# A transformer block and an expert adapter on one core: score stacks without pads, K split ahead of Q, batch 0's stacks read in two pieces

## The chip, the core and the metric

The kernel runs on one NeuronCore of a Trainium2 chip. TensorE (PE) multiplies matrices and transposes, VectorE (DVE) and ScalarE (ACT) work element by element, GpSimd (POOL) helps, and SyncE (SP) issues nearly all transfers. The engines run their own instruction lists and meet at semaphores. The metric is the device time of one launch in microseconds (us); lower is better.

## What is computed

Eight batches of 256 tokens with 128 features pass two layers. The first is attention with a bias per head and a mask, then a feed-forward part; the second is an adapter whose 32 x 32 matrix is picked per batch out of 16 experts.

```python
# layer 1, B=8, S=256, D=128, 16 heads of 8
emb = silu(sin_emb(timestep)) @ W_ada + b_ada
scale, shift = split(emb[:, None, :], 2, axis=-1)
x = ln(src) * (1 + scale) + shift
q, k, v = (heads(x @ W + b) for W, b in ((Wq, bq), (Wk, bk), (Wv, bv)))
scores = einsum('bhqd,bhkd->bhqk', q / sqrt(8), k) + attention_bias
scores = where(src_mask, -inf, scores)
ctx = merge(softmax(scores) @ v)
x = x + (ctx @ Wo + bo)
h = ln(x) * g2 + beta2
x = x + gelu2(h @ W1 + b1) @ W2 + b2          # gelu2(u) = u * sigmoid(1.702 u)
# layer 2, A=32
hidden = gelu(x @ down_W.T + down_b)
hidden = hidden @ expert_W[idx].T + expert_b[idx] + domain_emb[idx]
out = ln(hidden @ up_W.T + up_b + x) * ln_gamma + ln_beta
```

The attention bias is the large input: 8 x 16 x 256 x 256 numbers, 33.5 MB.

## The kernel before

Batch by batch, head by head: for each head TensorE writes mask and scores into one PSUM bank (lines 867 and 870), VectorE adds the bias that SP has read into the ring `F` and takes the row maximum (line 642), subtracts it (line 654), TensorE transposes the result, ScalarE takes the exponential (line 420), and every four heads TensorE multiplies with V. The rest of a batch's work (the feed-forward part of an earlier batch, the projections of the next) hangs on the heads as slots: each engine has a `table` that says after which head which step of which batch runs. Nothing is scheduled by a planner; the order of each engine is the order in which the code is written.

**Scores from stacks.** Q and K are float32, the score matmuls are bfloat16. Each of Q and K is split into three bfloat16 parts that sum to it: part 1 is ScalarE's rounded copy (line 410), then a rest, part 2 rounded from it, part 3 the rest of that. For batch 0 VectorE does the split (lines 593 to 601, Q then K, 3 operations each); for later batches GpSimd takes the rest (line 326) and part 3 (line 332), VectorE part 2 (line 739, in the slot after head 5). SP writes the parts to DRAM (`qparts_dram`, once; `kparts_dram`, three times, line 270) and reads them back as stacks: 3 x 3 x 8 = 72 rows in which every part of Q faces every part of K. A stack holds all 16 heads, 8 KB a row; Q's comes as three reads of 24 rows (line 276), K's as one of 72 rows (line 281). There are two buffers of each, used in turn. Rows 72 to 127 hold zeros that GpSimd sets at the start (line 306, from row 64 on), since the matmul at line 870 contracts over 128 rows.

**The start.** SP reads, in order: time steps, columns, x of batch 0, weights, identity, mask, the first bias group (four heads, 1 MB), x of the other seven batches, rows, domain numbers, the expert table. VectorE computes the time embedding (lines 533 to 560), the statistics and z1 of batch 0, then splits Q and K, then the domain chain (lines 614 to 620), the statistics of the other 14 tiles (lines 525 and 528), their inverse roots, and z1 of batch 1 (line 569), before its first score (line 642). TensorE projects Q (847) and K (848), then the expert weights (984 to 987), then the scores. The first score of a batch waits for the whole stacks (`q_in`, `k_in`).

Of the kernel before, what the change touches and what calls it, by code (L numbers as in the profile page):

```python
# [5 lines left out]
def cond_seq_kernel(nc, x, tstep, fside, domain, mask, wts, cols, rows, down, up, expert,  # L6
# [18 lines left out]
    P = 128  # L25
# [26 lines left out]
    with ctx:  # L52
# [90 lines left out]

        def turned_ctx_banks(c):

            return SB if c == B - 1 else (MB, MC)
# [3 lines left out]
            t_in dom_in ones_set pads_set stack_pads_set  # L150
# [71 lines left out]
        def _(sp):  # L222
# [30 lines left out]
            sp.dma_start(dom_i[:, :], domain.rearrange("(o b) -> o b", o=1).to_broadcast([A + 1, B])  # L253
                         ).then_inc(sm["dom_in"], 16)
            sp.dma_start(expert_sb, expert).then_inc(sm["expert_in"], 16)

            for b in range(B):
                if b >= 1:
                    load_mask(b)
                    load_bias(b, 0)  # L260
                else:
                    sp.wait_ge(sm["stack_pads_set"], 1)
# [11 lines left out]
                sp.wait_ge(parts_out[0], 16 * (b + 1))  # L274
                for j in range(NPARTS):
                    sp.dma_start(qstack[j * NPARTS * HD:(j + 1) * NPARTS * HD, b % 2, :, :]
                                 .rearrange("p h s -> p (h s)"),
                                 qparts_dram[b % 2].rearrange("i d h s -> (i d) (h s)")
                                 ).then_inc(q_in[b % 2], 16)
                sp.wait_ge(parts_out[1], 16 * NPARTS * (b + 1))  # L280
                sp.dma_start(kstack[0:KROWS, b % 2, :, :].rearrange("p h s -> p (h s)"),
                             kparts_dram[b % 2].rearrange("j i d h s -> (j i d) (h s)")
                             ).then_inc(k_in[b % 2], 16)
                for g in range(1, NG):
                    load_bias(b, g)
# [18 lines left out]
        def _(pool):  # L304
            for st in (qstack, kstack):
                last = pool.memset(st[64:P, :, :, :].rearrange("p n h s -> p (n h s)").bitcast(i32), 0)
            last.then_inc(sm["stack_pads_set"], 1)
            pool.wait_ge(sm["stack_pads_set"], 1)
# [33 lines left out]
            def gamma_beta(j):  # L342
# [11 lines left out]
                     6: [(lambda b: qk_part3(b, 0), -1), (lambda b: qk_part3(b, 1), -1)],  # L354
# [14 lines left out]
        def _(act):  # L369
# [31 lines left out]
            def qk_out(b):  # L401

                act.wait_ge(sm["qkp_done"], b + 1)
                if b >= 1:
                    act.wait_ge(sm["rest_ready"], b + 1)
                    act.wait_ge(parts_out[0], 16 * b)
                    act.wait_ge(parts_out[1], 16 * NPARTS * b)
                for w, bias, scale in ((0, qbias[:, :], QS), (1, col(BK), 1.0)):
                    for dst in (qkf[:, w, :], parts[:, w, 0, :]):
                        nc.scalar.activation(dst, MA[:, w * S:(w + 1) * S], ACT.Identity, bias=bias, scale=scale  # L410
                                             ).then_inc(sm["qk_ready"], 1)

# [84 lines left out]
            drain = {(B, 3): [(hT_out, y2)],  # L497
# [21 lines left out]
        def _(dve):  # L519
# [73 lines left out]
            for w in range(2):  # L593
                dve.wait_ge(sm["qk_ready"], 2 * (w + 1))
                nc.vector.tensor_tensor(out=qk_rest[:, w, :], in0=qkf[:, w, :], in1=parts[:, w, 0, :],
                                        op=ALU.subtract).then_inc(sm["rest_ready"], 1)
# [511 lines left out]
```

## Time and profile before

| | |
|---|---|
| time, median of 3 runs | 309.37 us (307.49 to 310.51) |
| the profiled execution, its own time | 309.16 us |
| its span in the profile | 307.2 us |
| busy: PE / DVE / ACT / POOL | 250.1 / 263.3 / 145.8 / 35.8 us |
| chain that ended last, by engine | DVE 64%, PE 19%, DMA 8%, issue 6% |
| moved by DMA | 53.70 MB, mean 175 GB/s |

The profile is of one execution. The times in it count from the start of the span; 2.0 us of the run's time lie outside. An engine's busy share is a mean over stages with different limits: in the first 34 us no scores are computed at all.

### The profile page before, as it was taken

How to read it: one execution, taken by the hardware profiler on the slowest of the kernel's cores; microseconds unless marked ns; L12 is line 12 of the kernel's file. 1: busy time of each engine (PE TensorE's matmuls, PEld its weight loads, DVE VectorE, ACT ScalarE, POOL GpSimd, SP SyncE). 2: the span in 40 equal slices, each digit the busy share in tenths (PEclk: the TensorE clock that was granted, in tenths of full speed). 3: DMA queues.
4: the chain of work that ended last, by engine and by line, in shares of the span. 5: the costliest groups of instructions: out<-in, count | busy, mean ns of one | idle time of the engine just before them, and what ended most of it. 6: DMA issues, size and time to landing. Idle time of an engine off the chain costs nothing.

```text
span 307.2 us, 6037 instructions
## 1 busy us (share of the span) xinstructions
PE 250.1 (81%) x1897; PEld 177.0 (58%) x1928; DVE 263.3 (86%) x1195; ACT 145.8 (47%) x286; POOL 35.8 (12%) x42
## 2 busy tenths in 40 slices
PE   0134487898799989998999899999998998999960
PEld 0114355576567757675776576667755775655620
DVE  5849289999999999999999999999999897633656
ACT  1230054575555556554656564565454455723150
POOL 9200021030011001100110030012000000200033
PEclk9999999999999999999999999999999999957675
DMA  5808997998994994599279908992891000000012
GB/s 159 233 26 208 306 338 210 296 317 224 310 282 117 216 341 144 157 253 342 66 191 288 332 13 219 303 284 65 218 335 55 2 0 2 1 1 0 2 51 85
DMA packets 55411, 53.70 MB, mean 175 GB/s; under 512 B 4498, under 2 KB 53939, under 8 KB 54228
## 3 DMA queue, kind: packets, MB, share of 16 engines
q1 hardware_dynamic: 55380, 53.31, 60.2%
q8 instruction: 16, 0.26, 0.4%
q14 instruction: 15, 0.12, 0.1%
HBM read 45.97 MB, written 7.34 MB: 174 GB/s over the span
## 4 chain that ended last, share of the span: by engine, by line
DVE 64%; PE 19%; DMA 8%; issue 6%; ACT 1%; SPq 1%; POOL 0%; DVEq 0%; ACTq 0%
DVE F L642 23%; DVE F L654 18%; DMA kstack<-kparts_dram 5%; PE bank L831 4%; PE bank L1018 3%; DVE u L734 2%; PE bank L961 2%; DVE u L721 2%; DMA kparts_dram<-parts 2%; PE bank L951 2%; DVE nt L205 2%; PE bank L870 2%; PE bank L998 1%; PE bank L898 1%; DVE z L713 1%
## 5 line engine op out<-in xcount | busy, mean ns | idle before, releaser
L420 ACT ACTIVATE PT<-bank 128x512 f32<-128x512 f32 x128 | 75.6, 598 | 76.2 <-PE bank L831 76.1
L642 DVE CUSTOM_DVE_ANT_0 F<-bank,F 128x256 f32<-128x256 f32 x256 | 97.1, 415 | 8.0 <-PE bank L870 8.0
L654 DVE TENSOR_SCALAR F<-F,mx 128x256 f32<-128x256 f32 x256 | 86.1, 380 | 0.0
L831 PE MATMUL bank<-idf,F 128*128 128x128 f32 x512 | 76.7, 273 | 0.3 <-ACT PT L420 0.2
L831 PEld LDWEIGHTS bank<-idf,F 128*128 128x128 f32 x512 | 59.7, 141 | 2.7 <-DVE F L654 0.9
L870 PE MATMUL bank<-kstack,qstack 128*128 128x256 bf16 x256 | 49.8, 277 | 11.1 <-DMA kstack<-kparts_dram 7.9
L867 PE MATMUL bank<-maskb,idb 128*128 128x512 bf16 x97 | 38.1, 393 | 10.2 <-DVE mx L642 9.5
L870 PEld LDWEIGHTS bank<-kstack,qstack 128*128 128x128 bf16 x256 | 25.4, 99 | 18.5 <-issue 1.6
L898 PE MATMUL bank<-PT,vaug 128*32 128x256 f32 x512 | 34.3, 385 | 0.0
L867 PEld LDWEIGHTS bank<-maskb,idb 128*128 128x128 bf16 x128 | 12.6, 99 | 34.7 <-DVE mx L642 18.0
L642 DVE DVE_READ_ACCUMULATOR2_ANT mx<- 128x1 f32 x256 | 20.5, 80 | 0.0
L898 PEld LDWEIGHTS bank<-PT,vaug 128*32 128x32 f32 x512 | 13.4, 109 | 10.9 <-issue 5.0
L961 PE MATMUL bank<-u,wts_sb 128*128 128x256 f32 x64 | 19.4, 455 | 0.0
L951 PE MATMUL bank<-hT,wts_sb 128*128 128x256 f32 x64 | 18.4, 416 | 0.0
L318 POOL TENSOR_SCALAR nanfix<-mx 128x32 f32<-128x32 f32 x8 | 1.8, 226 | 135.9 <-DVE mx L642 135.9
L721 DVE TENSOR_TENSOR u<-bank,cols_sb 128x512 f32<-128x512 f32 x16 | 10.9, 681 | 6.0 <-PE bank L951 6.0
L326 POOL TENSOR_TENSOR qk_rest<-qkf,parts 128x512 f32<-128x512 f32 x7 | 8.2, 1173 | 67.4 <-ACT parts L410 67.4
L961 PEld LDWEIGHTS bank<-u,wts_sb 128*128 128x128 f32 x64 | 13.8, 226 | 3.8 <-DVE u L734 0.9
L951 PEld LDWEIGHTS bank<-hT,wts_sb 128*128 128x128 f32 x64 | 11.9, 205 | 4.9 <-issue 3.2
L754 DVE BATCH_NORM_STATS2 st<-bank 128x6 f32<-128x128 f32 x16 | 3.7, 285 | 12.0 <-PE bank L831 12.0
L460 ACT ACTIVATE x3T<-bank,cols_sb 128x256 f32<-128x256 f32 x8 | 3.8, 473 | 19.9 <-PE bank L831 19.9
L383 ACT ACTIVATE x1T<-bank,ada 128x256 f32<-128x256 f32 x8 | 4.5, 560 | 17.8 <-PE bank L831 17.8
(118 smaller groups left out, 320.6 us busy)
## 6 DMA issues: line engine op xcount, KB each, us to landing
F<-in_fside SPq DMA_DIRECT2D x32, 1024.0 KB, 11.5
kparts_dram<-parts SPq DMA_DIRECT2D x24, 192.0 KB, 2.5
qstack<-qparts_dram SPq DMA_DIRECT2D x24, 192.0 KB
kstack<-kparts_dram SPq DMA_DIRECT2D x8, 576.0 KB
qparts_dram<-parts SPq DMA_DIRECT2D x8, 192.0 KB, 2.2
x_sb<-in_x SPq DMA_DIRECT2D x8, 128.0 KB, 5.9
out<-x_sb SPq DMA_DIRECT2D x3, 256.0 KB, 2.3
mask_sb<-in_mask SPq DMA_DIRECT2D x8, 64.0 KB, 9.6
```

Of the source, the lines that this page charges most:

```text
L326: pool.tensor_tensor(out=qk_rest[:, :, :], in0=qkf[:, :, :], in1=parts[:, :, 0, :], op=ALU.subtract).then_inc(sm["rest_ready"], 1)
L420: nc.scalar.activation(PT[:, k % NPT, :, :], ZB[k % 2][:, :].rearrange("p (t q) -> p t q", t=QT), ACT.Exp).then_inc(sm["probs_ready"], 1)
L642: last = nc.vector.tensor_tensor_reduce(out=F[:, r, h % G, t, :], in0=SB[h % 2][:, t * S:(t + 1) * S], in1=F[:, r, h % G, t, :], scale=1.0 ...
L654: last = nc.vector.tensor_scalar(z, z, mx[:, n % 2, t, h:h + 1], None, ALU.subtract)
L721: nc.vector.tensor_tensor(out=u[:, 2 * j:2 * j + 2, :], in0=(MB, MC)[j][:, :].rearrange("p (f s) -> p f s", f=2), in1=col(B1 + 2 * j, 2).u ...
L831: return mm(dst, src, idf[:, :], start=start, stop=stop, is_transpose=True)
L867: mm(bank[:, :], idb[:, :], maskb[:, n % 2, :, :].rearrange("p t s -> p (t s)"), start=True, stop=False)
L870: last = mm(bank[:, t * S:(t + 1) * S], qstack[:, n % 2, h, t * P:(t + 1) * P], kstack[:, n % 2, h, :], start=False, stop=(t == QT - 1))
L898: last = mm(CB[32 * j:32 * j + 32, (g % 2) * S:(g % 2 + 1) * S], vaug[:, c % 2, kt, h, :], PT[:, (H * c + h) % NPT, kt, :], start=(kt == 0 ...
L951: last = mm((MB, MC)[j][:, i * S:(i + 1) * S], W1[:, f * P:(f + 1) * P], hT[:, :], start=True, stop=True)
L961: mm(MA[:, 0:S], W2[:, f * P:(f + 1) * P], u[:, f, :], start=(f == 0), stop=False)
L1018: mm(o, eoT[:, b, t * P:(t + 1) * P], up_sb[:, :], start=True, stop=False)
```

## The change

Five edits, all for the start of the kernel, two of which also reach the later batches.

1. The zero rows go: score matmuls take rows 0 to 71 of both stacks, and GpSimd no longer sets the pads.
2. K is projected, written, split and sent out ahead of Q. In batch 0 Q's product gets a bank of its own (`q_bank`), so that ScalarE can begin with K.
3. Batch 0's stacks are read in two pieces, heads 0 to 3 and heads 4 to 15; the first score waits for the first pieces (`first_in`), head 4 for the others. Q's write and reads for batch 0 are issued by ScalarE (`first_q_stack`).
4. The domain numbers and the second bias group are read earlier.
5. VectorE does the domain chain and the statistics of two more batches ahead of the splits.

```diff
+        def q_bank(b):
+            return MB if b == 0 else MA
...
             sp.dma_start(idb[:, :], identb).then_inc(sm["idb_in"], 16)
+            sp.dma_start(dom_i[:, :], domain.rearrange("(o b) -> o b", o=1).to_broadcast([A + 1, B])
+                         ).then_inc(sm["dom_in"], 16)
             load_bias(0, 0)
+            load_bias(0, 1)
...
                 sp.wait_ge(sm["parts_ready"], 2 * b + 1)
-                sp.dma_start(qparts_dram[b % 2].rearrange("i d h s -> (d h) i s"),
-                             parts[:, 0, :, :]).then_inc(parts_out[0], 16)
-                sp.wait_ge(sm["parts_ready"], 2 * b + 2)
                 for i in range(NPARTS):
                     sp.dma_start(kparts_dram[b % 2, :, i].rearrange("j d h s -> (d h) j s"),
                                  parts[:, 1, :, :]).then_inc(parts_out[1], 16)
+                if b >= 1:
+                    sp.wait_ge(sm["parts_ready"], 2 * b + 2)
+                    sp.dma_start(qparts_dram[b % 2].rearrange("i d h s -> (d h) i s"),
+                                 parts[:, 0, :, :]).then_inc(parts_out[0], 16)
...
+                for h0, h1, done in ((0, G, sm["first_in"]), (G, H, k_in[0])) if b == 0 else ((0, H, k_in[b % 2]),):
+                    sp.dma_start(kstack[0:KROWS, b % 2, h0:h1, :].rearrange("p h s -> p (h s)"),
+                                 kparts_dram[b % 2].rearrange("j i d h s -> (j i d) (h s)")[:, h0 * S:h1 * S]
+                                 ).then_inc(done, 16)
...
-            for st in (qstack, kstack):
-                last = pool.memset(st[64:P, :, :, :].rearrange("p n h s -> p (n h s)").bitcast(i32), 0)
...
-                     6: [(lambda b: qk_part3(b, 0), -1), (lambda b: qk_part3(b, 1), -1)],
+                     6: [(lambda b: qk_part3(b, 1), -1), (lambda b: qk_part3(b, 0), -1)],
...
+            def first_q_stack(b):
+                act.wait_ge(sm["parts_ready"], 2)
+                act.dma_start(qparts_dram[0].rearrange("i d h s -> (d h) i s"),
+                              parts[:, 0, :, :]).then_inc(parts_out[0], 16)
+                act.wait_ge(parts_out[0], 16)
+                for h0, h1, done in ((0, G, sm["first_in"]), (G, H, q_in[0])):
+                    for j in range(NPARTS):
+                        act.dma_start(qstack[j * NPARTS * HD:(j + 1) * NPARTS * HD, 0, h0:h1, :]
+                                      .rearrange("p h s -> p (h s)"),
+                                      qparts_dram[0].rearrange("i d h s -> (i d) (h s)")[:, h0 * S:h1 * S]
+                                      ).then_inc(done, 16)
...
             def project_qk(b):
                 pe.wait_ge(sm["x1T_ready"], b + 1)
-                mm(MA[:, 0:S], WQ, x1T[:, b % 2, :], start=True, stop=True)
                 mm(MA[:, S:2 * S], WK, x1T[:, b % 2, :], start=True, stop=True).then_inc(sm["qkp_done"], 1)
+                mm(q_bank(b)[:, 0:S], WQ, x1T[:, b % 2, :], start=True, stop=True).then_inc(sm["qkp_done"], 1)
...
+                    if n == 0:
+                        pe.wait_ge(sm["idb_in"], 16)
+                        pe.wait_ge(sm["first_in"], 16 * (NPARTS + 1))
+                if h == (G if n == 0 else 0):
                     pe.wait_ge(q_in[n % 2], 16 * NPARTS * (n // 2 + 1))
                     pe.wait_ge(k_in[n % 2], 16 * (n // 2 + 1))
...
-                    last = mm(bank[:, t * S:(t + 1) * S], qstack[:, n % 2, h, t * P:(t + 1) * P],
-                              kstack[:, n % 2, h, :], start=False, stop=(t == QT - 1))
+                    last = mm(bank[:, t * S:(t + 1) * S], qstack[0:KROWS, n % 2, h, t * P:(t + 1) * P],
+                              kstack[0:KROWS, n % 2, h, :], start=False, stop=(t == QT - 1))
```

**SP's queue from the first bias group to batch 1's stacks.** Before (names: `F` the bias ring, `PT` the tile that first holds the expert table):

```order
L236 DMA F<-in_fside 128x8x256
L224 DMA x_sb<-in_x 128x2x128 x7
L251 DMA rows_sb<-in_rows 128x384
L253 DMA dom_i<-in_domain 33x8
L255 DMA PT<-in_expert 33x1088
L266 DMA qparts_dram<-parts 128x3x256
L270 DMA kparts_dram<-parts 128x3x256 x3
L276 DMA qstack<-qparts_dram 24x4096 x3
L281 DMA kstack<-kparts_dram 72x4096
L236 DMA F<-in_fside 128x8x256 x3
L287 DMA wts_sb<-in_wts 128x1024
```

Now, from the domain numbers on, with batch 1's rows behind:

```order
L252 DMA dom_i<-in_domain 33x8
L240 DMA F<-in_fside 128x8x256 x2
L228 DMA x_sb<-in_x 128x2x128 x7
L258 DMA rows_sb<-in_rows 128x384
L260 DMA PT<-in_expert 33x1088
L270 DMA kparts_dram<-parts 128x3x256 x3
L280 DMA kstack<-kparts_dram 72x1024
L280 DMA kstack<-kparts_dram 72x3072
L240 DMA F<-in_fside 128x8x256 x2
L293 DMA wts_sb<-in_wts 128x1024
L294 DMA down_sb<-in_down 128x32
L295 DMA up_sb<-in_up 33x128
L233 DMA mask_sb<-in_mask 128x2x256
L240 DMA F<-in_fside 128x8x256
L270 DMA kparts_dram<-parts 128x3x256 x3
L274 DMA qparts_dram<-parts 128x3x256
L280 DMA kstack<-kparts_dram 72x4096
L286 DMA qstack<-qparts_dram 24x4096 x3
```

A second bias group now stands ahead of the x loads, Q's transfers of batch 0 are gone from this queue, and in later batches Q's write and its stack come last.

**ScalarE after batch 0's projections**, now (before, there is no DMA on it):

```order
L415 ACTIVATE qkf<-bank,cols_sb 128x256
L415 ACTIVATE parts<-bank,cols_sb 128x256
L415 ACTIVATE qkf<-bank,qbias 128x256
L415 ACTIVATE parts<-bank,qbias 128x256
L393 ACTIVATE x1bT<-x1T,cols_sb 128x256
L400 ACTIVATE maskb<-mask_sb 128x512
L421 DMA qparts_dram<-parts 128x3x256
L426 DMA qstack<-qparts_dram 24x1024 x3
L426 DMA qstack<-qparts_dram 24x3072 x3
L385 ACTIVATE x1T<-bank,ada 128x256
```

The rows with `cols_sb` are K's and come first; seven DMAs stand between the mask and x1T of batch 1.

**VectorE between z1 of batch 0 and the inverse roots.** Now:

```order
L608 TENSOR_SCALAR ada<-bank,cols_sb 128x8
L621 CAST dom<-dom_i 33x8
L622 TENSOR_SCALAR dom<-dom 33x8
L623 TENSOR_TENSOR dom<-dom 33x8
L625 TENSOR_SCALAR dom<-dom,cols_sb 33x8
L626 TENSOR_TENSOR dom<-dom 33x8
L627 TENSOR_SCALAR dom<-dom 1x8
L544 BN_STATS st<-x_sb 128x6 x4
L547 BN_AGGR mv<-st 128x2 x4
L635 TENSOR_TENSOR qk_rest<-qkf,parts 128x256
L638 CAST parts<-qk_rest 128x256
L640 TENSOR_TENSOR parts<-qk_rest,parts 128x256
```

Before, the six split operations came right behind `ada`, and the domain chain and all 14 statistics behind them.

## Rows read from the trace of the kernel before

**Rows 1.** The chain of waits, 21 to 60 us: start us, us, what.

```profile
23.20 3.96 DMA kparts_dram<-parts
27.18 7.30 DMA kstack<-kparts_dram
...
40.46 0.04 DVE F L642
...
45.51 1.41 POOL parts L332 x2
...
47.92 2.63 DMA kparts_dram<-parts
...
50.57 6.91 DMA kstack<-kparts_dram
```

**Rows 2.** Timeline of the first 10 us: start us, us, engine, line, operation.

```profile
0.74 3.51 POOL L306 MEMSET qstack<- 64x4096 int32 x1 [0.29 <-POOLq L1098]
...
3.60 0.67 DVE L533 CAST emb<-emb_i 128x8 f32<-128x8 int32 x1 [3.60 <-DMA cols_sb<-in_cols]
...
4.18 3.53 POOL L306 MEMSET kstack<- 64x4096 int32 x1
4.30 3.44 DVE L535 TENSOR_SCALAR emb<-emb 128x8 f32<-128x8 f32 x1
4.58 5.08 SPq L224 DMA_DIRECT2D x_sb<-in_x  x7
7.78 1.81 POOL L309 MEMSET vaug<- 128x2048 f32 x1
...
9.91 0.17 DVE L550 TENSOR_SCALAR emb<-emb 128x8 f32<-128x8 f32 x1
```

**Rows 3.** DMA issues of four short stretches: count, KB each, us to landing.

```profile
wts_sb<-in_wts SPq DMA_DIRECT2D x1, 384.0 KB, 3.3
...
x_sb<-in_x SPq DMA_DIRECT2D x1, 128.0 KB, 6.8
...
qparts_dram<-parts SPq DMA_DIRECT2D x1, 192.0 KB, 2.1
```

**Rows 4.** Timeline, 16 to 36 us.

```profile
16.90 1.22 PE L847 MATMUL bank<-x1T,wts_sb 128*128 128x256 f32 x2 [0.66 <-ACT x1T L383]
...
19.01 0.47 ACT L410 ACTIVATE qkf<-bank,qbias 128x256 f32<-128x256 f32 x1 [2.16 <-PE bank L848]
...
19.88 0.42 DVE L595 TENSOR_TENSOR qk_rest<-qkf,parts 128x256 f32<-128x256 f32 x1 [4.07 <-ACT parts L410]
...
22.24 1.48 SPq L270 DMA_DIRECT2D kparts_dram<-parts  x3
...
23.36 2.81 DVE L525 BATCH_NORM_STATS2 st<-x_sb 128x6 f32<-128x128 f32 x14
...
23.43 3.55 PE L984 MATMUL bank<-dom,PT 33*32 33x8 f32 x64 [4.45 <-issue]
...
26.08 1.02 DVE L528 BATCH_NORM_AGGREGATE mv<-st 128x2 f32<-128x6 f32 x14
...
30.07 0.58 DVE L569 TENSOR_SCALAR z<-x_sb,mv,nt 128x128 f32<-128x128 f32 x2
...
35.77 0.42 DVE L642 CUSTOM_DVE_ANT_0 F<-bank,F 128x256 f32<-128x256 f32 x1 [5.12 <-PE bank L870]
```

**Rows 5.** Busy by stretch: us, engines' busy, granted TensorE clock, DMA share, GB/s.

```profile
36.00:40.00 4.00, 4.00 (x13) 2.34 (x12) 3.06 (x16) 0.95 (x3) 0.00 (x0) 1.00 1.10 349
```

**Rows 6.** Waits of the first 60 us: total us, times, longest.

```profile
PE bank L870 <- DMA kstack<-kparts_dram: 7.9, 1, 7.9
...
DVE F L642 <- PE bank L870: 6.5, 3, 5.1
```

**Rows 7.** The chain again, the 512-column matmul early and at batch 1's start.

```profile
37.01 0.43 PE bank L867
...
58.98 0.21 PE bank L867
```

More of the change, by code:

```diff
@@ L149, in cond_seq_kernel @@
         names = """w_in w2_in w2_halved cols_in rows_in down_in up_in expert_in idf_in idb_in
-            t_in dom_in ones_set pads_set stack_pads_set
+            t_in dom_in ones_set pads_set first_in
             emb_x emb_sin emb_exp emb_silu ada_mm ada_ready dom_ready wsel_mm wsel_ready
@@ L252, in _ @@
                          ).then_inc(sm["rows_in"], 16)
-            sp.dma_start(dom_i[:, :], domain.rearrange("(o b) -> o b", o=1).to_broadcast([A + 1, B])
-                         ).then_inc(sm["dom_in"], 16)
             sp.dma_start(expert_sb, expert).then_inc(sm["expert_in"], 16)
@@ L401, in qk_out @@
             def qk_out(b):
-                act.wait_ge(sm["qkp_done"], b + 1)
                 if b >= 1:
+                    act.wait_ge(sm["qkp_done"], 2 * b + 2)
                     act.wait_ge(sm["rest_ready"], b + 1)
@@ L407, in qk_out @@
                     act.wait_ge(parts_out[1], 16 * NPARTS * b)
-                for w, bias, scale in ((0, qbias[:, :], QS), (1, col(BK), 1.0)):
+                for w, src, bias, scale in ((1, MA[:, S:2 * S], col(BK), 1.0),
+                                            (0, q_bank(b)[:, 0:S], qbias[:, :], QS)):
+                    if b == 0:
+                        act.wait_ge(sm["qkp_done"], 2 - w)
                     for dst in (qkf[:, w, :], parts[:, w, 0, :]):
-                        nc.scalar.activation(dst, MA[:, w * S:(w + 1) * S], ACT.Identity, bias=bias, scale=scale
+                        nc.scalar.activation(dst, src, ACT.Identity, bias=bias, scale=scale
                                              ).then_inc(sm["qk_ready"], 1)
+            def first_q_stack(b):
[4 more added lines that the diff above has]
+                for h0, h1, done in ((0, G, sm["first_in"]), (G, H, q_in[0])):
+                    for j in range(NPARTS):
+                        act.dma_start(qstack[j * NPARTS * HD:(j + 1) * NPARTS * HD, 0, h0:h1, :]
+                                      .rearrange("p h s -> p (h s)"),
+                                      qparts_dram[0].rearrange("i d h s -> (i d) (h s)")[:, h0 * S:h1 * S]
+                                      ).then_inc(done, 16)
             def probs(c, h):
@@ L496, in _ @@
             y2, z = B - 2, B - 1
-            drain = {(B, 3): [(hT_out, y2)],
+            drain = {(-1, 10): [(first_q_stack, 0)],
+                     (B, 3): [(hT_out, y2)],
                      (B, 5): [(gelu, 0), (th_out, y2, 0), (ctxT_out, z), (th_out, y2, 1), (eo_out, 0),
@@ L590, in _ @@
                                     ).then_inc(sm["ada_ready"], 1)
[L593 to L596, printed above, removed]
-                dve.wait_ge(sm["rest_ready"], w + 1)
-                nc.vector.tensor_copy(parts[:, w, 1, :], qk_rest[:, w, :]).then_inc(sm["part2_ready"], 1)
-                dve.wait_ge(sm["part2_ready"], w + 1)
-                nc.vector.tensor_tensor(out=parts[:, w, 2, :], in0=qk_rest[:, w, :], in1=parts[:, w, 1, :],
-                                        op=ALU.subtract).then_inc(sm["parts_ready"], 1)
             dve.wait_ge(sm["dom_in"], 16)
@@ L621, in _ @@
             assert dchain[0] == 6
-            stats1(QT, B * QT)
+            EARLY = 3 * QT
+            stats1(QT, EARLY)
+            for k, w in enumerate((1, 0)):
+                dve.wait_ge(sm["qk_ready"], 2 * (k + 1))
+                nc.vector.tensor_tensor(out=qk_rest[:, w, :], in0=qkf[:, w, :], in1=parts[:, w, 0, :],
+                                        op=ALU.subtract).then_inc(sm["rest_ready"], 1)
+                dve.wait_ge(sm["rest_ready"], k + 1)
+                nc.vector.tensor_copy(parts[:, w, 1, :], qk_rest[:, w, :]).then_inc(sm["part2_ready"], 1)
+                dve.wait_ge(sm["part2_ready"], k + 1)
+                nc.vector.tensor_tensor(out=parts[:, w, 2, :], in0=qk_rest[:, w, :], in1=parts[:, w, 1, :],
+                                        op=ALU.subtract).then_inc(sm["parts_ready"], 1)
+            stats1(EARLY, B * QT)
             newton_seed(dve, mv1[:, QT:, 1], nt1[:, :, QT:], sm["stats1"], sm["y1_seed"],
```

22 lines of the change are left out of this document (6 added, 16 removed).

## The prediction, made before the changed kernel was run

> **What bounds the kernel now.** I read the chain of waits first, since it gives the order in which things had to end, then the timeline of the first 36 us, then transfers and rates. From about 58 us to the last batch the chain is VectorE at a steady pace and nothing that the change touches; so the question is when that pace can begin. It begins late for one reason: the first score matmul waits for batch 0's K stack, read from 27.18 and landed 7.30 us later, at 34.48 [rows 1]. The reader should also see that the chain doesn't leave the stacks there: batch 1's K stack lands at 57.48 (50.57 + 6.91), 23.0 us after batch 0's, and TensorE starts batch 1 on it [rows 1]. What comes earlier at the first stack is therefore kept only as far as batch 1's stacks come earlier too. The sum is made against the profiled execution, 309.16 us (span 307.2 and 2.0 around it), 0.2 under the median of the three runs.
>
> **Step 1, no pads.** VectorE's second operation, on 8 columns, runs from 4.30 to 7.74 and ends with GpSimd's memset of the K stack (4.18 to 7.71); the fifth, which starts after the memset of vaug, takes 0.17 us [rows 2]. Without the pads vaug's memset (1.81) starts at 0.74 and is over before VectorE's first operation at 3.60. At a spacing of 0.2 us for four short operations the fifth starts near 4.4 instead of 9.91: 5.5 us earlier [rows 2]. What follows up to x1T moves with it: the weights land 3.3 us after an issue that stands ahead of the x loads at 4.58, so before 8 us, while TensorE wants them at about 9 [rows 2, 3]. The 72-row matmuls themselves I cost at no change: TensorE goes by columns, and these stay. [...]
>
> **Step 2, K ahead of Q.** TensorE's first projection starts at 16.90 and takes 1.22, ScalarE begins only after both, at 19.01 [rows 4]. Now K starts at 16.90 - 5.5 = 11.4, is done at 12.6, and ScalarE's two writes end by 13.5.
>
> **Step 3, statistics and the second bias group put in front.** VectorE now does the domain chain (1.2 us) and four tiles of statistics before the K split, and these want x of batches 1 and 2. The first of those loads, issued at 4.58, landed after 6.8 us, at 11.4; the seven were issued 0.73 apart, so the second landed near 11.9 [rows 2, 3]. A further 1 MB now stands ahead of them on SP's queue; at the 349 GB/s that bias groups reach it takes 3.0 us, with dom_i's issue some 3.3 [rows 3, 5]. So x of batch 2 lands at 15.2, its two statistics and four aggregates (0.2 and 0.073 each, from 2.81 and 1.02 for 14) end at 15.9 [rows 4]. K's split, ready for since 13.5, thus starts 2.4 us late. Each split takes half of 22.24 - 19.88, 1.2 us [rows 4]: K is split at 17.1, Q at 18.3. K's write was first issued at 22.24 before; now at 17.15.
>
> **Step 4, out and back.** From K's first write issue to the last landing took 4.9 us in batch 0 (22.24 to 27.16) and 3.6 in batch 1, whose last write took 2.63 instead of 3.96 [rows 1, 4]. I take 3.8, between them and nearer batch 1, because no Q stack is being read on the same queue meanwhile: K's parts are out at 20.95. Q's write goes out on ScalarE at 18.35 and lands 2.1 us later [rows 3], say 20.5; three issues at 0.49 each (as K's writes, 1.48 for three) make the last small Q piece issued at 21.5. How soon it lands, no row shows: below by the 2.1 us of a 192 KB write, above by the whole 7.30 of the 576 KB stack read. I take 3.0, near the lower end, since a small piece is a quarter of a stack (2 KB of each 8 KB row), while K's large piece is already under way. First stack complete: 24.5, range 23.6 to 27. [...] Before, every data transfer ran on one queue, so no row shows two sharing. [...]
>
> **Step 5, VectorE's own work before the first score.** After Q's split, ten tiles of statistics (10/14 of 3.83 = 2.7) end at 21.0, and what follows up to z1 of batch 1 (27.1 to 30.65: 3.5) at 24.6 [rows 4]. The first read came 1.29 after the landing (34.48 to 35.77), now at 25.8 [rows 1, 4]: VectorE is ready 1.2 us before. It is the next bound if the stacks come sooner. ScalarE, blocked in its waits and seven issues until about 23, is not wanted before that. The expert table, also 3.3 us later, feeds 3.6 us of matmuls [rows 4] that end near 22.2 and are covered. First score: 34.48 - 24.5 = 10.0 us earlier.
>
> **Step 6, the second pieces.** VectorE read head 4 at 40.46, 4.7 us after head 0 [rows 1, 4]; now it wants it at 30.5. The large pieces, three quarters of two stacks, need by the 7.30 us row about 5.5 us from their last issue near 23: 28.5 to 29.5. Covered by one to two microseconds, and by nothing if that cover goes.
>
> **Step 7, batch 1.** Taking K's third part first saves half of GpSimd's pair, 0.70 [rows 1]. But Q's write and three Q stack reads now come after K's four issues on SP, and K's stack can't start until its parts are out (before, Q's stack filled that gap): I give back 0.7 to 1.2. The bias of batch 1, ahead of these on SP's queue, ends about 0.5 later against the first score than before, since the large pieces (0.9 MB) lie in front of it. Net +0.3 to +1.0, I take 0.6: batch 1's stacks land at 24.5 + 23.0 + 0.6 = 48.1 instead of 57.48. In later batches the same order costs nothing, for their stacks are ready long before use. **Sum:** -10.0 + 0.6 = -9.4, so 309.16 - 9.4 = 299.8 us.
>
> **The rivals.**
> A, the second pieces come late. SP issues two bias groups and W2 right behind K's pieces, and if these hold up ScalarE's last issues or its packets, head 4 waits. Price: one to two bias groups at 3.0 us less the cover of 1.5, so 1.5 to 4.5 us, passed on in full because VectorE makes batch 1's second part only after head 5. For: both queues are full just then. Against: Q's issues begin before the bias does. 301.3 to 304.3; chance 0.18.
>
> [...]
>
> [...]
>
> D, the gain isn't there: x of batch 2 or the parts land several microseconds later than worked out, and the stack is complete only at 29 to 31: 304 to 306.5. Against: the transfers named are all that is in the queue. 0.05.
>
> **The numbers.** Forecast 0.62, by itself 298.3 to 301.5 (the bounds of steps 4 and 7). A 0.18, B 0.12, C 0.03, D 0.05. The range 297.0 to 304.0 takes in A and B and a microsecond of scatter. About 1%, 3 us, is what a measurement can tell; faster by more than that, under 306.1, are the forecast, A, B and most of D: 0.93. Within 1%: 0.04; slower: 0.03.
>
> **What would show it.** VectorE's second and third operations at 0.2 us each and z1 of batch 0 near 9.4; K's write issued at 17 and waiting for x of batch 2; the first score read at 25 to 27; no wait for a stack at head 4; batch 1's first matmul at 48 to 49, now released by Q's stack rather than K's; the steady stretch as long as before. I am wrong if the first score comes after 29, if VectorE stalls at head 4 by over 2 us, or if batch 1's stacks land more than 25 us after batch 0's.

## The result, and the profile after

The changed kernel took 300.93 us, the median of four runs (298.01 to 310.18), against 309.36 for the kernel before (307.49 to 310.51): a ratio of 0.966, with an interval of 0.957 to 0.975. Run again beside fresh runs of the kernel before, it took 305.46 (302.91 to 308.30) against 308.66 (301.80 to 316.95). In that second set two runs of the kernel before, at a mean granted clock of 0.98, took 301.80 and 302.30, less than any of the change's four, at 0.948 to 0.971. So the clock has to be understood here: all runs of one kernel lie close to one line, on which 0.01 less of mean granted TensorE clock is 3 us more. Read off at the same clock (0.960, 25 runs of before and 8 of the change, with a slope of 298 us per unit fitted to the runs of the kernels below, e6 to e8 left out), before takes 308.4 and the change 304.7. So at equal clock the change is worth some 3.7 us, not the 8.4 between the first two medians. The ratios leave out the runs with a disturbed clock; without them this reading gives 3.4. The reading takes the clock as given: what a kernel's own pauses may do to the clock isn't in it.

The profiled execution took 302.50 us, with a span of 300.3. Its chain of waits (start us, us, what) answers to [rows 1]:

```profile
5.68 8.83 DMA x_sb<-in_x
...
18.00 3.03 DMA qparts_dram<-parts
...
22.05 7.96 DMA qstack<-qparts_dram
...
30.14 0.58 PE bank L889
...
39.26 0.68 POOL parts L334
...
41.46 3.37 DMA qparts_dram<-parts
...
45.60 8.32 DMA qstack<-qparts_dram
...
54.02 0.58 PE bank L889
```

What releases the first score is now Q's stack on ScalarE's queue, landed at 22.05 + 7.96 = 30.01 instead of K's at 34.48. It was read 5.1 us sooner than before (27.18), but a quarter of a stack took longer than the whole stack did (7.30). Batch 1's stack lands at 53.92, in the kernel before at 57.48.

The timeline of the changed kernel (start us, us, engine, line, operation, in brackets the idle time ahead and what ended it) answers to [rows 2, 4]:

```profile
3.75 0.17 DVE L554 TENSOR_SCALAR emb<-emb 128x8 f32<-128x8 f32 x1
...
4.49 0.17 DVE L569 TENSOR_SCALAR emb<-emb 128x8 f32<-128x8 f32 x1
...
9.47 0.60 DVE L588 TENSOR_SCALAR z<-x_sb,mv,nt 128x128 f32<-128x128 f32 x2
...
12.72 0.47 ACT L415 ACTIVATE qkf<-bank,cols_sb 128x256 f32<-128x256 f32 x1 [1.31 <-PE bank L867]
...
14.60 0.87 DVE L544 BATCH_NORM_STATS2 st<-x_sb 128x6 f32<-128x128 f32 x4 [3.11 <-DMA x_sb<-in_x]
...
16.87 1.48 SPq L270 DMA_DIRECT2D kparts_dram<-parts  x3
...
20.63 0.73 SPq L280 DMA_DIRECT2D kstack<-kparts_dram  x2
...
21.05 3.05 ACTq L426 DMA_DIRECT2D qstack<-qparts_dram  x6
...
21.40 1.02 SPq L240 DMA_DIRECT2D F<-in_fside  x2
...
22.47 5.92 SPq L293 DMA_DIRECT2D wts_sb<-in_wts  x1
...
23.55 0.58 DVE L588 TENSOR_SCALAR z<-x_sb,mv,nt 128x128 f32<-128x128 f32 x2
...
31.19 0.42 DVE L662 CUSTOM_DVE_ANT_0 F<-bank,F 128x256 f32<-128x256 f32 x1 [7.05 <-PE bank L892]
...
55.06 0.42 DVE L662 CUSTOM_DVE_ANT_0 F<-bank,F 128x256 f32<-128x256 f32 x1 [1.56 <-PE bank L892]
...
83.08 0.42 DVE L662 CUSTOM_DVE_ANT_0 F<-bank,F 128x256 f32<-128x256 f32 x1
```

Up to K's write everything is where it was forecast. Then, in the 1.8 us from 20.63, SP issues K's small and large piece and two bias groups and begins on W2 (an issue that lasts 5.92 us), while ScalarE is still issuing Q's six. VectorE stands ready from 24.1 and waits 7.05 us. Its first score of batches 0, 1 and 2 comes at 31.19, 55.06 and 83.08, in the kernel before at 35.77 [rows 4], 59.67 and 85.13: 4.6, 4.6 and 2.05 us sooner. What the time does after that is seen in a view by stretch (us from:to, length, busy time and instructions of PE, PEld, DVE, ACT, POOL, granted clock, DMA share, GB/s), first of the changed kernel:

```profile
23.50:26.00 2.50, 0.00 (x0) 0.00 (x0) 0.64 (x4) 0.00 (x0) 0.00 (x0) 1.00 0.89 197
26.00:28.50 2.50, 0.00 (x0) 0.00 (x0) 0.00 (x0) 0.00 (x0) 0.00 (x0) 1.00 1.08 262
...
53.50:57.50 4.00, 3.48 (x15) 2.76 (x16) 1.08 (x5) 1.05 (x2) 0.00 (x0) 0.57 1.10 349
57.50:61.50 4.00, 4.00 (x38) 2.72 (x37) 2.70 (x15) 2.02 (x5) 0.00 (x0) 1.00 1.10 342
254.30:300.30 46.00, 34.04 (x166) 20.87 (x164) 27.45 (x123) 18.19 (x41) 7.03 (x6) 0.81 0.08 24
```

and of the kernel before, its steady stretch and its drain (from the last score that VectorE reads to the end):

```profile
114.26:256.40 142.14, 133.10 (x1082) 96.63 (x1094) 138.73 (x633) 78.51 (x152) 11.10 (x16) 1.00 0.62 179
...
256.40:307.20 50.80, 38.75 (x166) 23.38 (x164) 27.43 (x123) 18.30 (x41) 7.03 (x6) 0.73 0.07 22
```

So the 6.9 us between the two spans are made of two parts. Batches 0 and 1 give 2.05 net, and the steady batches keep that (last score read at 254.31 against 256.37). The drain gives 4.8: 46.0 us at a mean granted clock of 0.81 instead of 50.8 at 0.73, with the same 166 matmul records and VectorE's busy time equal to 0.02. The change edits nothing there.

### The profile page after: what moved, and what is told of

The parts are those of the page before. It is cut to its first block, busy times and chain, and to the rows that moved or that the text cites. A ratio compares the mean times of both kernels' runs of the same rounds, so it can differ in the third digit from the quotient of the medians.

```text
span 300.3 us, 6069 instructions
## 1 busy us (share of the span) xinstructions
PE 249.0 (83%) x1928; PEld 175.2 (58%) x1928; DVE 257.3 (86%) x1195; ACT 145.7 (49%) x286; POOL 28.7 (10%) x40
## 4 chain that ended last, share of the span: by engine, by line
DVE 63%; PE 17%; DMA 10%; issue 6%; SPq 2%; ACT 1%; ACTq 0%; POOL 0%; DVEq 0%
DVE F L662 24%; DVE F L674 18%; DMA qstack<-qparts_dram 5%; PE bank L851 4%; DMA x_sb<-in_x 3%; PE bank L1040 3%; DVE u L754 2%; DVE u L741 2%; DMA qparts_dram<-parts 2%; PE bank L983 2%; PE bank L973 2%; DVE nt L209 1%; PE bank L889 1%; PE bank L920 1%; DVE z L733 1%
## 5 line engine op out<-in xcount | busy, mean ns | idle before, releaser
L851 PE MATMUL bank<-idf,F 128*128 128x128 f32 x512 | 77.5, 274 | 0.3 <-ACT PT L438 0.2
L889 PE MATMUL bank<-maskb,idb 128*128 128x512 bf16 x128 | 50.1, 392 | 20.6 <-DMA qstack<-qparts_dram 10.9
L851 PEld LDWEIGHTS bank<-idf,F 128*128 128x128 f32 x512 | 60.4, 141 | 3.1 <-DVE F L674 0.9
L892 PE MATMUL bank<-kstack,qstack 72*128 72x256 bf16 x256 | 50.3, 278 | 0.0
L892 PEld LDWEIGHTS bank<-kstack,qstack 72*128 72x128 bf16 x256 | 25.6, 100 | 18.3 <-issue 1.4
L889 PEld LDWEIGHTS bank<-maskb,idb 128*128 128x128 bf16 x128 | 12.6, 98 | 36.7 <-issue 19.1
L920 PEld LDWEIGHTS bank<-PT,vaug 128*32 128x32 f32 x512 | 13.4, 109 | 10.9 <-issue 5.0
L983 PE MATMUL bank<-u,wts_sb 128*128 128x256 f32 x64 | 17.6, 422 | 0.0
L973 PE MATMUL bank<-hT,wts_sb 128*128 128x256 f32 x64 | 17.1, 392 | 0.0
L741 DVE TENSOR_TENSOR u<-bank,cols_sb 128x512 f32<-128x512 f32 x16 | 10.9, 680 | 4.4 <-PE bank L973 4.4
L983 PEld LDWEIGHTS bank<-u,wts_sb 128*128 128x128 f32 x64 | 12.7, 209 | 2.9 <-issue 0.4
L973 PEld LDWEIGHTS bank<-hT,wts_sb 128*128 128x128 f32 x64 | 11.0, 190 | 4.2 <-issue 2.9
L445 ACT ACTIVATE ctxA<-bank 128x512 f32<-128x512 f32 x16 | 9.6, 597 | 7.0 <-PE bank L920 7.0
## 6 DMA issues: line engine op xcount, KB each, us to landing
F<-in_fside SPq DMA_DIRECT2D x32, 1024.0 KB, 12.6
```

What stands on the lines that cost most here:

```text
L445: nc.scalar.activation(ctxA[:, 2 * j:2 * j + 2, :], CB[:, :].rearrange("p (g q) -> p g q", g=2), ACT.Copy).then_inc(sm["ctxA_ready"], 1)
L741: nc.vector.tensor_tensor(out=u[:, 2 * j:2 * j + 2, :], in0=(MB, MC)[j][:, :].rearrange("p (f s) -> p f s", f=2), in1=col(B1 + 2 * j, 2).u ...
L851: return mm(dst, src, idf[:, :], start=start, stop=stop, is_transpose=True)
L889: mm(bank[:, :], idb[:, :], maskb[:, n % 2, :, :].rearrange("p t s -> p (t s)"), start=True, stop=False)
L892: last = mm(bank[:, t * S:(t + 1) * S], qstack[0:KROWS, n % 2, h, t * P:(t + 1) * P], kstack[0:KROWS, n % 2, h, :], start=False, stop=(t = ...
L920: last = mm(CB[32 * j:32 * j + 32, (g % 2) * S:(g % 2 + 1) * S], vaug[:, c % 2, kt, h, :], PT[:, (H * c + h) % NPT, kt, :], start=(kt == 0 ...
```

## The experiments

The theory was that Q's small pieces are slow because of what SP puts into the shared DMA engines at the same moment, and that batch 1 can't come sooner because of the bytes queued in front of its stacks. The rivals: slowness of ScalarE's queue itself, and the new order of K and Q. All times in the table are us; the first three columns are VectorE's first score of a batch, "at 0.960" is the mean of all runs moved along the common line to that clock (an estimate, standard error 0.1 to 0.8). The table takes the changed kernel's two sets of runs together, and those of the pads alone.

| kernel | batch 0 | batch 1 | batch 2 | span (clock) profiled | median | at 0.960 |
|---|---|---|---|---|---|---|
| before | 35.77 | 59.67 | 85.13 | 307.2 (0.955) | 309.4 | 308.4 |
| changed | 31.19 | 55.06 | 83.08 | 300.3 (0.965) | 300.9 / 305.5 | 304.7 |
| e5, changed again | 32.01 | 56.67 | 83.47 | 300.8 (0.971) | 305.5 | (with the above) |
| e1, hold | 25.68 | 53.83 | 81.64 | 307.9 (0.929) | 304.6 | 301.0 |
| e2, pads only | 30.16 | 53.36 | 80.15 | 297.4 (0.971) | 302.3 | 302.8 |
| e11, pads again | 30.92 | 54.72 | 80.38 | 305.5 (0.943) | 303.8 | (with e2) |
| e3, old order | 31.31 | 54.64 | 83.05 | 305.3 (0.948) | 305.4 | 302.8 |
| e4, hold and old order | 25.78 | 53.41 | 82.42 | 301.8 (0.952) | 304.1 | 301.3 |
| e9, e4 and W2 late | 27.10 | 51.48 | 79.91 | 294.6 (0.974) | 299.5 | 300.1 |
| e10, pads and W2 late | 30.98 | 52.88 | 79.08 | 299.3 (0.961) | 302.4 | 302.5 |
| e6, e9 and a bias group between | 25.27 | 54.27 | 83.64 | 321.3 (0.899) | 315.2 | 305.1 |
| e7, e10 and a bias group between | 30.28 | 58.62 | 87.88 | 322.7 (0.924) | 323.8 | 312.4 |
| e8, e6 without the second group up | 23.89 | 54.76 | 83.64 | 316.3 (0.920) | 318.3 | 305.6 |

**e1, hold.** SP issues K's large piece, and all behind it, only when the small pieces have landed.

```diff
                 for h0, h1, done in ((0, G, sm["first_in"]), (G, H, k_in[0])) if b == 0 else ((0, H, k_in[b % 2]),):
+                    if h0 == G:
+                        sp.wait_ge(sm["first_in"], 16 * (NPARTS + 1))
                     sp.dma_start(kstack[0:KROWS, b % 2, h0:h1, :].rearrange("p h s -> p (h s)"),
```

> The changed kernel, but SP issues K's large piece, the bias groups behind it and W2 only once the four small pieces have landed. Theory (shared engines): the small Q pieces, issued by 22.1, landed at 30.0 because their packets stood against K's large piece and two bias groups of SP's queue; held back, they land at 24 to 26, the first score is read at 25.5 to 27.5 instead of 31.2, head 4 then waits for the large pieces, which start only after, until about 31 to 33. Rival (the reads are slow by themselves, being issued by ScalarE, of 24 rows, right behind the write): they land at 29 to 30 as before, and the first score stays at 31.

The first score came at 25.68 instead of 31.19. ScalarE's queue and its issues are what they were (six issues in 2.90 us against 3.05); only SP's transfers behind the small pieces are gone. The theory of the neighbours holds, and with it the prediction's own 25.8 for the first score. But batch 1 gained only 1.2 of these 5.5 us and batch 2 1.4. The profiled run ended 7.6 us later than that of the change, because its drain was longer:

```profile
252.90:307.90 55.00, 42.68 (x166) 24.87 (x164) 27.79 (x123) 18.30 (x41) 7.03 (x6) 0.66 0.07 20
```

Those are again the same 166 matmul records as in the two drains above, now 9.0 us longer than in the changed kernel at 0.66 instead of 0.81. Against before on its chip the ratio is 0.990 (0.980 to 1.000).

**e2, pads only**, and **e11**, the same kernel once more. The kernel before, without the memsets and their wait, and with 72 rows in the score matmuls; nothing else of the change.

```diff
-            for st in (qstack, kstack):
-                last = pool.memset(st[64:P, :, :, :].rearrange("p n h s -> p (n h s)").bitcast(i32), 0)
...
-                    last = mm(bank[:, t * S:(t + 1) * S], qstack[:, n % 2, h, t * P:(t + 1) * P],
-                              kstack[:, n % 2, h, :], start=False, stop=(t == QT - 1))
+                    last = mm(bank[:, t * S:(t + 1) * S], qstack[0:KROWS, n % 2, h, t * P:(t + 1) * P],
+                              kstack[0:KROWS, n % 2, h, :], start=False, stop=(t == QT - 1))
```

> The kernel before, with rows 0 to 71 in the score matmuls and without the pads, nothing else. Theory: this part alone carries what came at the first score. VectorE's start is 5.5 us earlier, and since all of batch 0's chain hangs on it, batch 0's stacks land near 29.0 instead of 34.5 (30.0 in the changed kernel) and batch 1's near 52 instead of 57.5 (53.9 in the changed kernel); the time falls by about 5.5 us. Rival: the x loads, which land until 14.4, hold up the statistics and z1 of batch 1, so that only 3 us or less arrive at the first score.

> The kernel before without the pads, unedited from the second run, for more runs beside those of before on one chip. Theory (the gain is the 5.5 us of VectorE's start, and the clock in the drain adds scatter only): batch 2 begins at 80 to 80.5 again, 5 us before the kernel before, and at an equal granted clock the span is 4.5 to 5.5 us under that of before. Rival (the second run was lucky in its clock): the difference at equal clock is 3 us or less.

The whole K stack, read in one piece on one queue, lands here sooner than the change's small pieces (chain of e2):

```profile
17.80 3.92 DMA kparts_dram<-parts
21.74 7.13 DMA kstack<-kparts_dram
...
41.34 4.22 DMA kparts_dram<-parts
45.58 6.89 DMA kstack<-kparts_dram
```

At 28.87 (in e11 at 29.62) against 30.01, and the first three batches start 1.0, 1.7 and 2.9 us sooner than in the changed kernel (e11: 0.3, 0.3 and 2.7). At equal clock the pads alone are worth 5.6 us, the whole change 3.7: the other parts together cost about 2. Against before on the same chip the ratios are 0.982 (0.969 to 0.994) and 0.981 (0.966 to 0.995).

**e3, old order.** The changed kernel with Q ahead of K again in the batches after the first: SP's writes and stack reads, and GpSimd's third parts (only these lines are shown; SP's go back likewise).

```diff
-                     6: [(lambda b: qk_part3(b, 1), -1), (lambda b: qk_part3(b, 0), -1)],
+                     6: [(lambda b: qk_part3(b, 0), -1), (lambda b: qk_part3(b, 1), -1)],
```

> The changed kernel, but in batches 1 to 7 GpSimd's third parts, the writes and the stack reads stand in the order of the kernel before (Q ahead of K; K's stack last). Theory (the order costs): from the first write's issue to the last landing batch 1 took 14.0 us in the changed kernel and 11.3 before, because Q's write and its stack come behind K's and nothing is read while they go out; with the order back batch 1's stacks land near 51.5 to 52 instead of 53.9, TensorE's pause of 3.2 us falls under 1.5, and its clock stays at the high level. Rival (the queue is fuller): bias and large pieces hold up batch 1's transfers whatever their order, the landing stays at 53.5 to 54.

**e4, hold and old order**, both edits.

> Both of the last edits on the changed kernel: SP holds K's large piece and the bias back until the small pieces have landed, and batches 1 to 7 go in the order of before. If both theories hold, the first score is read at 25.5 to 27.5, head 4 at 31 to 33, batch 1's stacks land at 48 to 50, and the run is 3 to 5 us shorter than the changed kernel at the same clock in the last 40 us. If the small reads are slow by themselves or the order is free, one of the two gains is missing.

In e3 batch 1's stack landed at 46.19 + 7.42 = 53.61 (changed 53.92), and batch 2 started at the same time to 0.03. In e4 it landed at 51.96, in e1, with the new order, at 52.69. So the order is worth 0.3 to 0.7 us at batch 1, and at batch 2 nothing that these traces show (e1 81.64, e4 82.42). It isn't what holds batch 1. At equal clock e3 comes 1.9 us under the change (standard errors 0.7 and 0.4) and e4 0.3 over e1, too little for four runs each. Both landings missed what was expected (51.5 to 52 and 48 to 50). The chain of e4 shows what holds batch 1:

```profile
22.07 2.53 DMA qstack<-qparts_dram
...
38.18 5.51 DMA kparts_dram<-parts
43.71 8.25 DMA kstack<-kparts_dram
```

The small Q pieces take 2.53 instead of 7.96 us. But batch 1's first write, issued at 36.22 instead of 39.95, starts a way that ends only at 51.96: K's write takes 5.51 (2.63 in the kernel before) and the read 8.25 (6.91). The write stands behind W2, a mask and a bias group, issued at 27.32, 31.88 and 32.30 and landed only 10.9, 7.1 and 9.3 us later; what slows the read, issued at 43.71, this trace does not say.

**e5, the changed kernel again,** unedited.

> The changed kernel once more, unedited. [...] Rival: the changed kernel has a shorter drain of its own; then the repeat shows 46 again whatever its clock does.

It gave 32.01, 56.67 and 83.47, the same picture, and the spread of runs told of at the start. The question was the drain, which in the six profiles before this one (before, changed, e1 to e4) took 46.0 to 55.0 us. Here it took 46.0 us at a clock of 0.81, as in the first profile of the changed kernel. So this pair does not tell luck in the drain from a drain that the change itself shortens. The two profiles of the pads do, for that kernel: 46.0 us at 0.81 (e2) and 53.8 at 0.68 (e11).

**e9, e4 and W2 late.** W2 and the adapter's two small matrices are loaded behind batch 1's stacks instead of batch 0's.

```diff
-                if b == 0:
+                if b == 1:
                     sp.dma_start(wts_sb[:, 6 * D:], wts[:, 6 * D:]).then_inc(sm["w2_in"], 16)
...
-            drain = {(0, 15): [(halve_w2, 0)],
+            drain = {(1, 15): [(halve_w2, 0)],
```

> The run with small pieces held apart and the old order in later batches, and W2 with the two small weights read after batch 1's bias (VectorE halves W2 a batch later); batch 1's first bias group stays ahead of its writes, unlike in the last three runs, whose stack reads took 12 us behind that group. Theory (bytes in front of batch 1): without 0.5 MB ahead of them the writes land in 3 to 4 us instead of 5.5, batch 1's stacks at 49.5 to 50.5 instead of 52.0, and batch 2 begins at 79 to 81 instead of 82.4. Rival (W2 fills gaps that are there anyway): 51.5 to 52.5 and 82 or later.

**e10, pads and W2 late**, the same edit on e2.

> The kernel before without the pads, with W2 and the two small weights read after batch 1's bias. Theory (bytes in front of batch 1): batch 1's writes land in 2.3 to 3 us instead of 4.2, its stacks near 51 instead of 52.5, batch 2 begins at 78.5 to 79.5 instead of 80.2. Rival (W2 fills gaps): no change, 80.2.

With half a megabyte less in front, batch 1's stack lands 1.6 us sooner in e9 than in e4 (50.32) and 1.3 sooner in e10 than in e2 (51.14), and batch 2 starts 2.5 and 1.1 sooner (1.3 against e11). The chains of e9 and of e10:

```profile
23.52 2.39 DMA qstack<-qparts_dram
...
38.13 5.11 DMA kparts_dram<-parts
43.27 7.05 DMA kstack<-kparts_dram
```

```profile
41.46 2.73 DMA kparts_dram<-parts
44.20 6.94 DMA kstack<-kparts_dram
```

That is what the theory of bytes in front says of the landings. Of the writes it came true in e10 (2.73 instead of 4.22), not in e9: 3 to 4 us were expected there, and K's write still took 5.11, so that the gain lies in the read. e9 is the fastest kernel found: 299.51 (296.55 to 305.58, six runs) against 312.33 on its chip, a ratio of 0.973 (0.961 to 0.985), at equal clock 8.3 us under before and some 4.6 under the change. It was not run beside the changed kernel on one chip.

**e6, a bias group between.** The same theory carried further: in e9, each later batch's first bias group (1 MB) also leaves its place ahead of the writes, and stands between them and the stack reads.

```diff
                     load_mask(b)
-                    load_bias(b, 0)
...
+                if b >= 1:
+                    load_bias(b, 0)
                 if b >= 2:
                     sp.wait_ge(sm["scores_done"], H * (b - 1))
```

> The run with small pieces held apart and the old order in later batches, plus one edit on SP's queue: W2 and the two small weights are read after batch 1's bias instead of before it (VectorE halves W2 a batch later), and a batch's first bias group is issued between its writes and its stack reads instead of ahead of the writes. Theory (the queue in front of batch 1): batch 1's writes took 5.5 us to land because 1 MB of bias and 0.5 MB of W2 stood ahead of them; now they land in 2.2 to 3.5 us, batch 1's stacks at 48 to 50 instead of 52.0, its first score is read at 49 to 51 instead of 53.4, TensorE keeps its clock, and batch 2 begins at 75 to 77 instead of 82.4. Rival (the stacks are slow whatever stands ahead): landing at 51.5 to 52.5.

**e7,** the same on e10, and **e8**, e6 with the second bias group of batch 0 back behind its stack.

> The kernel before without the pads (nothing else of the change), plus the same edit on SP's queue. Theory (the queue in front of batch 1): its first score stays at 30.2 us, batch 1's stacks land at 50 to 51 instead of 52.5 and batch 2 begins at 77.5 to 79 instead of 80.2, since here batch 0's heads end only near 52. Rival (the stacks are slow whatever stands ahead): no change, 80.2. Against the run with the queue edit on the changed start it tells what the earlier first score is worth once batch 1 is not held: 2 to 3 us by the theory, nothing if DMA is the bound.

> The run with the queue edit, and the second bias group back behind the small pieces. Theory (step 3 of the prediction): the group ahead of the x loads costs VectorE its 3.1 us of waiting for x of batch 2; without it K is split by 14.8 instead of 16.9, the small pieces land at 21.5 to 23 instead of 24.6, the first score is read at 22.5 to 24.5. The second group then lands near 29 and head 4 waits for the large pieces, as it does with the group in front. Rival (DMA bounds the start): batch 1 begins no earlier than in the run before.

All three came out slower than the kernel before, and the gains expected of e6 and e7 at batches 1 and 2 missed. Their low place at 0.960 (305.1 for e6, 305.6 for e8) shows what that column leaves out: TensorE stops six to eight times for a K stack (24.9, 30.6 and 22.7 us in all in e6, e7 and e8), their clock is 0.895 to 0.947, and the column charges none of that to the edit. The chain of e6:

```profile
37.99 2.74 DMA kparts_dram<-parts
40.76 12.22 DMA kstack<-kparts_dram
...
67.71 2.71 DMA kparts_dram<-parts
70.46 11.89 DMA kstack<-kparts_dram
```

The writes are quick (2.74), but the reads, one megabyte right ahead of them, take 12 us instead of 7 (11.89 to 14.53 in the five batches whose read is on the chain). The summary of waits shows TensorE held up again and again:

```profile
PE bank L892 <- DMA kstack<-kparts_dram: 24.9, 8, 6.1
```

What was meant to move bytes away from the path moved them on it. e8's first score is the earliest of all (23.89), and its batch 1 is no earlier than e6's (54.76 against 54.27), as the rival in its forecast had it.

## Why the prediction came out as it did

The total lay within the range, 300.93 for a forecast of 299.8, and that was in good part luck: the second set's median, 305.46, lies outside it. By its own signs the prediction was wrong, for the first score came after 29 (31.19). Its reasons were right only up to K's write, and two errors cancelled: less came from batches 0 and 1 than forecast (2.05 us of 9.4 kept at batch 2), and 4.8 came from the drain's clock, which the prediction didn't consider.

**Step 1** was right. The fifth short operation of VectorE starts at 4.49 (forecast 4.4; before 9.91, [rows 2]), z1 at 9.47 (forecast 9.4). The 72-row matmul takes what the 128-row one took (277 ns before), as this group of the changed kernel shows (busy us, mean ns of one):

```profile
L892 PE MATMUL bank<-kstack,qstack 72*128 72x256 bf16 x256 | 50.3, 278 | 0.0
```

For these bfloat16 matmuls the time goes by columns: on the changed kernel's chain, among its first scores, one of 512 columns takes 0.43 us (at 31.58) and two of 256 take 0.44 (at 32.01). e2 shows that this step alone carries 5.6 us at equal clock, all of the net gain and more.

**Steps 2 and 3** were right. ScalarE begins K at 12.72 (TensorE was to be done at 12.6). The first four statistics wait 3.11 us for x, landed at 14.51 (forecast 15.2), and K's write goes out at 16.87 (forecast 17.15). On ScalarE's queue nothing had gone out yet.

**Step 4** failed, "I take 3.0, near the lower end". K's parts were out at 20.63 (forecast 20.95), but the last small Q piece was issued at 22.05 (forecast 21.5) and landed 7.96 us later, even above the upper bound of 7.30, and the first stack was complete at 30.01 instead of 24.5. The step's range to 27 did not follow from its own bound either: 21.5 + 7.30 is 28.8. (Nor do the forecast's 298.3 to 301.5 come out of the bounds of steps 4 and 7; these give 298.6 to 302.7.) e4, e6 and e9 give the reason: with SP's bulk held back, the same reads on the same queue land after 2.53, 2.24 and 2.39 us. What the step missed is that the bound was taken from a stack read ahead of which nothing stood on another queue, and that not only K's large piece but two bias groups, and then W2, follow at once. Which of these the small pieces stand against most, no run separates. From 23.5 to 28.5, while the compute engines have next to nothing to do, the DMA engines are 0.89 and 1.08 busy and move 197 and 262 GB/s, against 1.10 and 349 in [rows 5]: most of their time is taken by other work. Whose it is, the DMA view by queue shows for 23.5 to 26 (packets, MB, share of the 16 engines); q10 is ScalarE's, which moved nothing before the change:

```profile
q1 hardware_dynamic: 178, 0.45, 80.3%
q10 hardware_dynamic: 29, 0.05, 8.9%
```

In the next 2.5 us it is 0.56 MB (93.4%) for SP's queue and 0.10 (14.3%) for ScalarE's: the two do not share evenly here. In both stretches the two shares add up to the busy share of the 16 DMA engines (0.89 and 1.08), so the transfers of either issuing engine take time of the same 16. The mis-sized term is the 0.9 us that my 3.0 stood over the lower bound of 2.1; no run shows it. What the runs show in its place is 5.4 to 5.7 us between sharing and not sharing (7.96 against 2.53, 2.39 and 2.24).

**Step 5** was right: VectorE was ready at 24.1 (forecast 24.6). It just wasn't the next bound.

**Step 6** was not put to the test by the change, because the first score itself came so late: VectorE read head 4 at 36.12, 4.9 us after head 0 (before 4.7), with no wait. In e6, where the small pieces landed early and K's large one was held, TensorE waits there (start us, us, engine, line, operation):

```profile
31.06 0.58 PE L892 MATMUL bank<-maskb,idb 128*128 128x512 bf16 x1 [2.31 <-DMA kstack<-kparts_dram]
```

In e1 and e4 it stands still for 1.50 and 0.77 us at the same place, put down to no releaser. So the cover of 1 to 2 us is gone once step 4 is mended by holding SP back: rival A's wait, from another cause.

**Step 7** was right in its difference, batch 1's stack 23.9 us after batch 0's (forecast 23.6), and wrong in its reason. That distance isn't fixed: with the first score 5.5 us sooner (e1, e4) it becomes 27 to 28, because with W2 in front batch 1's stack lands at 52 to 56 (e4 51.96, e5 55.95) whenever batch 0 starts. In the runs in which step 4's landing came true, the sum would still have failed here by 4 us or more (51.96 in e4, 52.69 in e1, 48.1 forecast). Batch 1 then gave back 2.5 us more, which no step had. TensorE pauses for the stack (start us, us, engine, line, operation, in brackets the pause; the changed kernel, e5 and e3):

```profile
54.02 0.58 PE L889 MATMUL bank<-maskb,idb 128*128 128x512 bf16 x1 [3.23 <-DMA qstack<-qparts_dram]
...
56.04 0.38 PE L889 MATMUL bank<-maskb,idb 128*128 128x512 bf16 x1 [2.75 <-DMA qstack<-qparts_dram]
...
54.01 0.38 PE L889 MATMUL bank<-maskb,idb 128*128 128x512 bf16 x1 [2.77 <-DMA kstack<-kparts_dram]
```

In the changed kernel the stretch behind the pause runs at a granted clock of 0.57. In e5, the same kernel, it stays at 1.00, and batch 1 takes 26.80 us instead of 28.02; the kernel before took 25.46. So the clock goes with 1.2 of the 2.5; the rest was not settled. The other profiles bear this out. Where the clock stayed at 1.00 (before, e2, e5, e10, e11; pauses of 0.69 to 2.75 us) batch 1 took 25.5 to 26.8 us, where it fell (changed, e1, e3, e4, e9; pauses of 2.77 to 6.70) 27.8 to 29.0. An earlier batch 0 makes TensorE wait longer for batch 1's stack (3.23 us in the changed kernel, 5.30 in e4, 6.70 in e1), and part of the gain goes there. The pause's length alone does not sort the profiles: after 2.75 us in e5 the clock stayed, after 2.77 in e3 it fell, and after the 7.72 before the changed kernel's first score it reads 1.00 (30 to 34). By stretch, first e5 and then e3 (the clock is the third number from the end):

```profile
56.00:58.00 2.00, 1.96 (x16) 1.64 (x16) 1.01 (x5) 0.89 (x2) 0.00 (x0) 1.00 1.10 347
...
54.00:56.00 2.00, 1.99 (x12) 1.47 (x13) 0.78 (x4) 0.88 (x2) 0.00 (x0) 0.72 1.09 345
56.00:58.00 2.00, 2.00 (x14) 1.21 (x16) 1.31 (x6) 0.77 (x2) 0.00 (x0) 0.50 1.13 355
```

**The rivals.** A named the mechanism, bias groups that hold up ScalarE's packets, but set it at head 4; it struck the small pieces, and the price came at the first score. D's stack time, 29 to 31, is what happened, though not by D's causes: x of batch 2 and K's parts were on time. Its total of 304 to 306.5 is where the change stands at equal clock (304.7) and where the second set of runs fell. I had held against it that "the transfers named are all that is in the queue", and left out what follows them. B (0.12) was that TensorE's slow matmuls at the first scores end sooner, because the pause ahead of them is shorter, worth up to 6.5 - 5.1 = 1.4 us of VectorE's waits [rows 6]: 298.4, or 297.0, the lower end of the range, if the small pieces land at once too. Slow means 0.43 us for 512 columns instead of 0.21 [rows 7]. That the pause has this effect was my estimate, which no run shows, and it was hardly shorter, 7.72 us before the first score against 7.91 before. Yet the slow matmuls ended 3.6 us into the scores (30.14 to 33.7) instead of 5.1 (from 35.10, the first on record, to 40.2), at a granted clock that reads 1.00 in both. GpSimd began batch 1's third parts (39.26) 9.25 us after the first stack's landing instead of 11.03 [rows 1], 1.8 us less, which is what the shorter slow stretch would give; no run tested it alone. C (0.03) was a steady stretch slowed by the 72-row matmuls. It is refuted: the batch after the second takes 29.13 us in both kernels, the steady stretch is as long as before (142.09 and 142.14) at a granted clock of 1.00 in both, and a score matmul takes 278 ns against 277.

**What the range did not contain** is the drain. In the profiles (e6 to e8 aside) it lasted 43.4 us at a granted clock of 0.86 (e9) to 55.0 at 0.66 (e1). This is more than the change itself moves. A forecast to 2 us from one profile needs that row: it says how lucky the profiled run was. Whether an earlier end changes the drain's clock is open; the two profiles of the same kernel (e2 at 0.81, e11 at 0.68) say that it varies by itself.

## What to carry to other kernels

Cost a small transfer on a second queue by what the first queue issues at that moment, not by its size (here 7.96 us with its bulk, 2.24 to 2.53 without): put a wait between the urgent pieces and the bulk behind them, and then look at what the bulk, now later, stands in front of. A gain at the first stage is kept only if every later stage that is already pinned by the queue is moved too (e1's first score came 5.5 us sooner than the change's, its batch 1 only 1.2); read each stage's start, not the first alone. When the runs of one kernel scatter by 5%, compare them at equal granted clock, ask whether an edit's own pauses moved that clock, and split the difference of two profiles by stretch before crediting the edit with all of it.

## What was not expected of the hardware

- Three reads of 48 KB (2 KB rows) landed 2.2 to 2.5 us after the last issue with the other queue's bulk held back (e4, e6, e9), and 7.96 us after it while that queue moved large transfers on the same DMA engines (its share of them 80.3%, ScalarE's 8.9%, from 23.5 to 26).
- A stack read with 1 MB issued right ahead of it took 12.2 us, with that megabyte ahead of the writes instead 6.9 to 8.6 at batch 1; in the first case the later batches' reads on the chain took 11.9 to 14.5 (e6).
- The drain of these kernels, with the same numbers of instructions, took from 43.4 to 55.0 us as the mean granted clock went from 0.86 to 0.66. In the fastest one it is spread like this (e9):

```profile
251.20:294.60 43.40, 30.91 (x166) 18.98 (x164) 29.54 (x123) 18.22 (x41) 7.20 (x6) 0.86 0.08 25
```

TensorE is busy for 30.9 of the 43.4 us there, and for 42.7 of 55.0 in e1: the 11.8 us more of matmul time are as much as the whole difference. Whether a pause makes the clock fall, and if so why not in every run, no run here settles.
